# x@W's second half moved ahead of the edge counting, sums over relations before they are turned, and a shorter warm-up

## The chip, the cores and the metric

The kernel runs on one core of a Trainium2 chip. The metric is the device time of one execution in microseconds. The engines that matter are TensorE (PE: matrix products; PEld: loads of its stationary operand), VectorE (DVE), ScalarE (ACT), GpSimd (POOL) and SyncE (SP), which issues the transfers. Each works through its own list of instructions in order; between lists there are semaphores.

## What is computed

A graph of 625 nodes with 1024 features each and 20000 edges (source, destination, one of 8 relations) goes through two layers:

```
h   = x @ W                                           # attention layer
e   = exp(-leaky_relu(al[src] + ar[dst]))             # al = h @ a_l, ar = h @ a_r
x1  = layernorm(x + elu(sum_dst e * h[dst] / sum_dst e))
u   = x1 @ root + bias + sum_r mean_r(x1) @ weight[r] # relational layer, 8 relations
z   = [u, x1] @ w_gate + b_gate
out = layernorm(x1 + tanh(u) * z + x1 * (1 - z))
```

Both layers need, for each pair of nodes, how many edges of each relation lead from one to the other. The attention layer needs that count summed over the relations, and turned (its rows and columns exchanged). The kernel counts with products of one-hot matrices.

## The kernel before

Nodes lie in NT = 5 tiles of P = 128 (the last has 113), features in KT = 8 chunks of 128, and the output features in two halves of H2 = 512. Every fp32 product is made of three: high times high, low times high and high times low, where the high part is a rounded copy (ScalarE) and the low part the difference (VectorE or GpSimd). An item is such a triple for one chunk and one tile (`product_item`, lines 1161 to 1170).

**x@W.** For each half, 8 chunks x 5 tiles of items. A chunk of W comes into one of RING = 4 raw buffers (SP, `load_chunk`), ScalarE makes the high part (`split_chunk`, L532), VectorE the low part (`split_low`, L793). SP may overwrite a raw buffer when the low part is made, ScalarE a high part when TensorE has used it. x comes turned, in 8 chunks too (L358), and is split in the same way (L545, L805). TensorE begins with WARM = 26 products of a matrix of ones, 128 columns wide (L1188), then does all 8 chunks of half 0 with two small insertions for the edge ranges (L1192, L1197), and AHEAD = 2 chunks of half 1. The other 6 chunks are spread over the first SPREAD = 15 counting windows, two items each.

**Counting.** The edges are sorted by destination. There are 40 windows of 16 destinations; `window_limits` finds on the chip which edge tiles reach into a window. In one pass of a window VectorE builds five one-hot matrices (`hots`, L917) into five slots, and TensorE multiplies them with the one-hot of the sources in ten products (`counts`, L1244), into a pair of PSUM banks. Two products by zeros open a window (L1259) and one closes it (L1262). Then ScalarE copies the pair into `Cst` (`copy_window`, L566). Two of the 40 windows (1 and 10) have a second pass. There is one bank pair (5 and 6) at first, so that a window waits for the copy of the one before; when x@W has left its banks, from window TWINS on, banks 2 and 3 are a second pair in turn with the first.

Eight windows fill the counts of one destination tile j. They are written to DRAM (SP, `flush`) for the relational layer, and turned and summed for the attention layer in `turn_counts` (L1211): for each of the five source tiles, eight products, one per relation, with the 128 x 128 block of counts stationary and the identity moving, accumulated in PSUM. In the eight windows after tile j's, the first five do one source tile each. ScalarE copies the result to `att16` (L577).

**Other work set in windows.** VectorE: the low part of h's first half (`low_h`, L871), dots of h with a (L877), draining the second half of h in 15 pieces (`drain_h`), the attention values (`leaky` L893, `att_mult` L899, `att_low` L904). ScalarE: copies of h (L553, L555), `add_ar`, exp, high parts. TensorE: the broadcast of al (L1275), `att_h` for finished tiles (L1219 to L1221, six products per tile), `row_sums` (L1227, ten products of 2 columns). The window in which each is done follows from SPREAD: AL_W, E_W, MULT_W, `hp_w`.

**After the windows** TensorE does `att_h` for tile 3, `turn_counts` for tile 4 (40 products in a row), the rest of `att_h`, and goes on to the norm and the second layer; from here the change touches nothing.

Of the kernel before, what the change touches and what calls it, by code (L numbers as in the profile page):

```python
# [5 lines left out]
def gat_rgcn_kernel(nc, dst_cols, src_cols, type_cols, dst_units, xT, x, weights, a, bias, b_gate, counts_dram, out):  # L6
# [36 lines left out]
    PART_A = H2 // P  # L43
# [15 lines left out]
    with ctx:  # L59
# [51 lines left out]
        with ExitStack() as early:  # L111
            oh_s = sb("oh_s", [P, ALL_TILES * P], bf16, early)
            Cst = [None, sb("Cst1", [P, NT, R, P], f32r, early)]
            Cst[0] = sb("Cst0", [P, NT, R, P], f32r, early)
            lohi_row = sb("lohi_row", [1, WINDOWS], i32, early)
            zeros = sb("zeros", [P, P], bf16, early)
            with ExitStack() as setup:
                ints = sb("ints", [P, 3, TILES], i32, setup)
                src_tile = sb("src_tile", [P, TILES], i32, setup)
                src_in = sb("src_in", [P, TILES], i32, setup)  # L120
                src_h = sb("src_h", [P, ALL_TILES, 2], f16, setup)
                code_f = sb("code_f", [P, TILES], f32, setup)
# [12 lines left out]
            hot = sb("hot", [P, BODY * NP], bf16, early)  # L135
            with ExitStack() as dotting:
                a_bc = sb("a_bc", [P, 2 * D], f32, dotting)
            al_bc = sb("al_bc", [P, NP], f32, early)
            tmp = [sb(f"tmp{b}", [P, NP], f32, early) for b in range(2)]
            diag = tmp[0]  # L140
# [40 lines left out]
        def turn_blocks(part):  # L181
            return (0, PART_A) if part == 0 else (PART_A, NT)

# [30 lines left out]
        window_copied = sem("window_copied")  # L214
        turned = sem("turned")
# [76 lines left out]
        AHEAD = 2  # L292
        SPREAD = 15
        WARM = 26
# [5 lines left out]
        SPLIT_AT = {RING - 1: 0, RING: 2, RING + 1: 4, RING + 2: 6, RING + 3: 8}  # L300
# [11 lines left out]
        TWINS = AL_W + 1  # L312

        def window_bank(w):
            return 2 if w >= TWINS and (w - TWINS) % 2 == 0 else 5

# [14 lines left out]
        def _(sp):  # L331
# [23 lines left out]
            for k in range(KT):  # L355
                if k < RING:
                    load_chunk(0, k, first=True)
                sp.dma_start(xT_raw[:, k, :], xT[k * P:(k + 1) * P, :]).then_inc(xT_here[k], 16)  # L358
                if k == 2:
                    sp.dma_start(units_i[:, :], dst_units).then_inc(edges_here, 16)  # L360
                    sp.dma_start(ints[:, 0, :], dst_cols).then_inc(edges_here, 16)
                    sp.dma_start(ints[:, 1, :], src_cols).then_inc(edges_here, 16)
                    sp.dma_start(ints[:, 2, :], type_cols).then_inc(edges_here, 16)
            sp.dma_start(a_bc[:, :], a[0, :].partition_broadcast(P)).then_inc(a_here, 16)
            load_ahead(0)
# [155 lines left out]
        def _(act):  # L521
# [19 lines left out]
            for k in range(KT):  # L541
                if k < RING:
                    split_chunk(0, k, first=True)
                act.wait_ge(xT_here[k], 16)
                nc.scalar.copy(M_hi[0][:, k, 0:N], xT_raw[:, k, :]).then_inc(xT_hi_done, 1)  # L545
            for k in range(RING):
                split_chunk(0, k + RING)
# [9 lines left out]
            for t in range(NT):  # L557
                copy_h(0, t)

            def copy_window(w):  # L560
                j, v = divmod(w, PER)
                act.wait_ge(window_counted, w + 1)
                if v == 0 and j >= 2:
# [6 lines left out]
                               .rearrange("p b (q d) -> p b q d", d=WIN)).then_inc(window_copied, 1)  # L570

# [22 lines left out]
            for w in range(WINDOWS):  # L594
                copy_window(w)
                for k in range(RING - 1, KT):
                    if w == SPLIT_AT[k]:
                        split_chunk(1, k)
                if COPY_FROM + NT <= w < COPY_FROM + NT + RING:
                    split_chunk(SEG_Z, w - COPY_FROM - NT)  # L600
                for j in range(NT - 1):
                    for part in range(2):
                        if w == PER * (j + 1) + (PART_A - 1 if part == 0 else NT - 1):
# [16 lines left out]

            for part in range(2):
# [141 lines left out]
        def _(dve):  # L763
# [81 lines left out]
            lows(2)  # L845
            unit_limits()
            edge_keys()
            lows(3)
# [9 lines left out]
            for c in range(AHEAD):  # L858
                split_low(1, c)
                one_hots(4 + c)  # L860
            dve.wait_ge(lohi_turned, 1)
            v.tensor_copy(lohi_row[:, :], ps[0:1, 6 * H2:6 * H2 + WINDOWS]).then_inc(row_done, 1)
            for c in range(4 + AHEAD, KT):
                one_hots(c)
# [9 lines left out]
            def dot(half, lr, t, source, junk):  # L874
# [3 lines left out]
                                       ALU.mult, ALU.mult, accum_out=dots[r, at:at + 1]).then_inc(dot_done, 1)  # L878

# [42 lines left out]
            for w in range(WINDOWS):  # L922
# [4 lines left out]
                if w < RING - 1 - AHEAD:  # L927
                    split_low(1, AHEAD + w)
                for k in range(RING - 1, KT):
                    if w == SPLIT_AT[k] + 1:  # L930
                        split_low(1, k)
                if w < NT:
                    low_h(w)
                if NT <= w < 3 * NT:
                    t, lr = divmod(w - NT, 2)
                    if w == NT:
                        dve.wait_ge(a_here, 16)
                    else:
                        dve.wait_ge(dot_done, w - NT)
                    dot(0, lr, t, h_raw[0:rows(t), t, :], h_part(1, 1, NT - 1))  # L940
# [215 lines left out]
        def _(pe):  # L1156
# [38 lines left out]
            chunk_items(3, 4, 5, 6)  # L1195
# [8 lines left out]
            def turn_counts(j, part, blocks=None):  # L1204
# [46 lines left out]
            for w in range(WINDOWS):  # L1251
# [4 lines left out]
                if w == TWINS:  # L1256
# [10 lines left out]
                for j in range(NT - 1):  # L1267
                    m = w - PER * (j + 1)
                    if 0 <= m < NT:
                        turn_counts(j, 0 if m < PART_A else 1, (m,))  # L1270
# [213 lines left out]
```

## Time and profile before

| what | us |
|---|---|
| median of 3 runs (1004.27 to 1006.47) | 1005.56 |
| the profiled execution, its own time | 1005.25 |
| its span, from the first to the last instruction | 1003.40 |
| TensorE busy in the span | 990.5 |
| VectorE busy | 391.1 |
| ScalarE busy | 278.0 |
| GpSimd busy | 254.1 |

A row of the timeline has the start, the duration, the engine, the line, the operation with what it writes and reads, its shape, and a count where neighbours were merged; in brackets stands how long the engine was idle before it and what ended that. Matmuls overlap, so the cost of one in a row of many is the distance from one start to the next, not its duration.

### The profile page before, as it was taken

Reading aid. Unit: us, or ns where it says so; the run is one execution under the profiler, and the core shown is the slowest. Engines: PE = TensorE matmul, PEld = TensorE weight load, DVE = VectorE, ACT = ScalarE, POOL = GpSimd, SP = SyncE. Lnnn points to the kernel's source line nnn. Section 1 sums busy time; section 2 is a strip of 40 time slices with the busy share of each in tenths; the row PEclk is TensorE's granted clock in tenths of the full one; section 3 lists DMA queues with packets and bytes.
Section 4 is the critical chain, followed back from the end, with each engine's and each line's share of the span. In section 5 each row is a group of like instructions: output and inputs, shape, how many; then the busy total and the mean of one; then the engine's idle time right before and its main releaser. Section 6 shows DMA issues by size and latency. Waiting matters only on the chain.

```text
span 1003.4 us, 14843 instructions
## 1 busy us (share of the span) xinstructions
PE 990.5 (99%) x5272; PEld 836.8 (83%) x5272; DVE 391.1 (39%) x746; ACT 278.0 (28%) x477; POOL 254.1 (25%) x196
## 2 busy tenths in 40 slices
PE   9999999999999999999999999999999999999997
PEld 7777678878888888888988888988988888888886
DVE  6887973541430520430341232232232233112277
ACT  4332453761221221221221222212212212212332
POOL 0000002036423223223132142231231231326730
PEclk9999999999999999999999999999999999999999
DMA  7114557055311411321331131141051041212402
GB/s 262 53 57 124 150 146 249 1 202 164 117 45 43 139 54 43 117 73 42 107 84 42 68 120 35 31 159 41 12 170 42 21 159 42 73 43 74 137 1 102
DMA packets 69005, 91.42 MB, mean 91 GB/s; under 512 B 9396, under 2 KB 35475, under 8 KB 68838
## 3 DMA queue, kind: packets, MB, share of 16 engines
q1 hardware_dynamic: 68966, 90.90, 29.0%
q8 instruction: 24, 0.39, 0.2%
q14 instruction: 15, 0.12, 0.0%
HBM read 75.19 MB, written 15.69 MB: 91 GB/s over the span
## 4 chain that ended last, share of the span: by engine, by line
PE 95%; DVE 2%; ACT 1%; issue 0%; POOL 0%; DVEq 0%; ACTq 0%
PE ps L1164 21%; PE ps L1166 21%; PE ps L1165 21%; PE ps L1385 9%; PE ps L1384 9%; PE ps L1244 6%; PE ps L1211 2%; PE ps L1439 1%; PE ps L1440 1%; PE ps L1438 1%; PE ps L1219 1%; PE ps L1188 1%; PE ps L1221 1%; PE ps L1220 1%; PE ps L1373 0%
## 5 line engine op out<-in xcount | busy, mean ns | idle before, releaser
L457 POOL TENSOR_TENSOR w_lo<-w_raw,w_hi 128x512 fp32r<-128x512 f32 x168 | 217.3, 1298 | 707.3 <-ACT w_hi L532 548.6
L532 ACT CAST w_hi<-w_raw 128x512 fp32r<-128x512 f32 x184 | 114.8, 624 | 459.9 <-PE ps L1166 388.9
L1164 PE MATMUL ps<-w_hi,M_hi 128*128 128x512 f32 (+1 forms) x560 | 221.1, 395 | 0.1
L1166 PE MATMUL ps<-w_lo,M_hi 128*128 128x512 f32 (+1 forms) x560 | 219.0, 391 | 0.0
L1165 PE MATMUL ps<-w_hi,M_lo 128*128 128x512 f32 (+1 forms) x560 | 218.8, 391 | 0.0
L1038 DVE SCALAR_TENSOR_TENSOR u<-ps,scale,u 128x512 f32<-128x512 f32 (+1 forms) x90 | 66.4, 745 | 315.5 <-PE ps L1166 315.5
L1384 PE MATMUL ps<-C_hi,x_hi 128*128 128x320 f32 (+3 forms) x640 | 184.4, 306 | 0.0
L1385 PE MATMUL ps<-C_hi,x_lo 128*128 128x320 f32 (+3 forms) x640 | 184.3, 306 | 0.0
L1164 PE MATMUL ps<-w_hi,M 128*128 128x512 f32 (+1 forms) x360 | 140.3, 390 | 0.0
L1166 PE MATMUL ps<-w_lo,M 128*128 128x512 f32 (+1 forms) x360 | 140.2, 390 | 0.0
L1165 PE MATMUL ps<-w_hi,M 128*128 128x512 f32 (+1 forms) x360 | 140.2, 389 | 0.0
L1164 PEld LDWEIGHTS ps<-w_hi,M_hi 128*128 128x128 f32 (+1 forms) x560 | 104.3, 186 | 24.0 <-issue 0.6
L1166 PEld LDWEIGHTS ps<-w_lo,M_hi 128*128 128x128 f32 (+1 forms) x560 | 104.1, 186 | 23.7
L1165 PEld LDWEIGHTS ps<-w_hi,M_lo 128*128 128x128 f32 (+1 forms) x560 | 104.4, 186 | 22.5
L1384 PEld LDWEIGHTS ps<-C_hi,x_hi 128*128 128x128 f32 (+1 forms) x640 | 120.7, 189 | 0.9
L1385 PEld LDWEIGHTS ps<-C_hi,x_lo 128*128 128x128 f32 (+1 forms) x640 | 120.9, 189 | 0.3
L1166 PEld LDWEIGHTS ps<-w_lo,M 128*128 128x128 f32 (+1 forms) x360 | 66.7, 185 | 15.0
L1165 PEld LDWEIGHTS ps<-w_hi,M 128*128 128x128 f32 (+1 forms) x360 | 66.7, 185 | 14.7
L1164 PEld LDWEIGHTS ps<-w_hi,M 128*128 128x128 f32 (+1 forms) x360 | 66.7, 185 | 14.6
L917 DVE TENSOR_SCALAR hot<-table,key 128x640 bf16<-128x640 f16 x210 | 65.8, 383 | 19.8 <-PE ps L1244 17.9
L1244 PE MATMUL ps<-hot,oh_s 128*128 128x320 bf16 x420 | 63.8, 299 | 1.7 <-DVE hot L917 0.9
L1043 DVE TENSOR_REDUCE col_sum<-C_hi 128x640 f32<-128x3200 f32 x8 | 47.9, 5983 | 42.4 <-DMA C_hi<-C_dram 42.4
(169 smaller groups left out, 776.8 us busy)
## 6 DMA issues: line engine op xcount, KB each, us to landing
w_raw<-weights SPq DMA_DIRECT2D x184, 256.0 KB, 2.8
C_dram<-Cst SPq DMA_DIRECT2D x25, 512.0 KB, 6.0
C_hi<-C_dram SPq DMA_DIRECT2D x8, 1600.0 KB, 6.8
z<-b_gate SPq DMA_DIRECT2D x5, 512.0 KB, 9.7
u<-bias SPq DMA_DIRECT2D x5, 512.0 KB, 7.4
xT_raw<-xT SPq DMA_DIRECT2D x8, 312.5 KB, 6.7
u<-x SPq DMA_DIRECT2D x4, 512.0 KB, 5.0
last_raw<-weights SPq DMA_DIRECT2D x8, 256.0 KB, 5.9
```

The costliest lines, as they stand in the source:

```text
L457: pool.tensor_tensor(w_lo[k % RING][:, :], w_raw[k % RING][:, :], w_hi[k % RING][:, :].bitcast(f32), ALU.subtract).then_inc(w_lo_done, 1)
L532: nc.scalar.copy(w_hi[k % RING][:, :], w_raw[k % RING][:, :]).then_inc(w_hi_done, 1)
L917: v.tensor_scalar(hot[:, s * NP:(s + 1) * NP], table[:, :], float(WIN * w), key[:, ds(tile + s, 1)], ALU.add, ALU.is_equal).then_inc(built ...
L1038: v.scalar_tensor_tensor(u[r, t, half * H2:(half + 1) * H2], bank(t, rows(t)), scale[odd][r, t:t + 1], u[r, t, half * H2:(half + 1) * H2], ...
L1043: v.tensor_reduce(col_sum[:, :], C_hi[:, :, :].bitcast(f32).rearrange("p m n -> p n m"), X, ALU.add)\
L1164: mm(o, lhs_hi[:, k, c], w_hi[k % RING][:, :], start=opens, stop=False)
L1165: mm(o, lhs_lo[:, k, c], w_hi[k % RING][:, :], start=False, stop=False)
L1166: last = mm(o, lhs_hi[:, k, c], w_lo[k % RING][:, :], start=False, stop=closes_)
L1211: last = mm(bank(turn_bank(j, part), c0=(m - m0) * P, c=P), Cst[j % 2][:, m, r, :], ident_r[:, :], start=r == 0, stop=r == R - 1)
L1244: last = mm(bank(window_bank(w) + c, c=SPLIT), oh_s[:, ds(edge + s * P, P)], hot[:, s * NP + c * SPLIT:s * NP + (c + 1) * SPLIT], start=Fa ...
L1384: mm(o, x1_hi[r, m, f], C_hi[r, m, c0:c0 + cn], start=m == 0, stop=False)
L1385: last = mm(o, x1_lo[r, m, f], C_hi[r, m, c0:c0 + cn], start=False, stop=m == NT - 1)
```

## The change

- **Warm-up:** WARM goes from 26 to 8; each product is now 512 columns wide (the ones broadcast four times).
- **Start of x@W:** chunks 0 and 1 of half 0 are done in rounds: high x high for all five tiles, then low x high, then high x low, each round waiting only for the part that it needs. SP sends the edge lists after chunk 3 (before: 2), x's chunks 4 to 7 behind W's chunks 4 to 7 (before: ahead), and chunks 0 to 3 of half 1 after `a`. ScalarE's order follows. VectorE makes the lows of chunk 3 before `unit_limits` and `edge_keys`; TensorE does L1192 after chunk 3 (before: 2).
- **Half 1 ahead:** AHEAD goes from 2 to 5 chunks, SPREAD from 15 to 7 windows (15 items). ScalarE's splits of half 1 all stand before the windows. VectorE does all five `low_h`, three low parts and seven dots after window 0's one-hots, and the other three dots after windows 1 to 3. As everything that follows from SPREAD, draining, dots, al and the attention values come eight windows earlier at first, and the second bank pair from window 16 (before: 23).
- **Sums, then turns:** `turn_counts` is replaced by `sum_counts` and `turn_sums`. A sum has the identity stationary and the counts of three (or two) source tiles moving, 384 (or 256) columns, eight products for eight relations. ScalarE copies it to the new `all_r`, and three (or two) products turn it. The four steps stand in the windows 0 to 3 after a tile's.
- **After the windows:** `att_h(1, 0)` stands first, then the sums of tile 4, turns between `att_h(1, 1)`, then the rest.

```diff
-    PART_A = H2 // P
+    PART_S = (NT + 1) // 2
+            all_r = sb("all_r", [P, PART_S * P], f32r, early)
...
-        AHEAD = 2
-        SPREAD = 15
-        WARM = 26
+        AHEAD = 5
+        SPREAD = 7
+        DOTS_AHEAD = 7
+        WARM = 8
-        TWINS = AL_W + 1
+        TWINS = AL_W + 2
-            return 2 if w >= TWINS and (w - TWINS) % 2 == 0 else 5
+            return 2 if w >= TWINS and (WINDOWS - w) % 2 == 0 else 5
...
             for k in range(KT):
-                if k < RING:
-                    load_chunk(0, k, first=True)
+                load_chunk(0, k, first=k < RING)
                 sp.dma_start(xT_raw[:, k, :], xT[k * P:(k + 1) * P, :]).then_inc(xT_here[k], 16)
-                if k == 2:
+                if k == RING - 1:
...
+            def copy_summed(j, part):
+                m0, m1 = turn_blocks(part)
+                act.wait_ge(summed, 2 * j + part + 1)
+                act.wait_ge(turned, 2 * j + part)
+                nc.scalar.copy(all_r[:, 0:(m1 - m0) * P], bank(turn_bank(j, part), c=(m1 - m0) * P)).then_inc(summed_read, 1)
...
-                        if w == PER * (j + 1) + (PART_A - 1 if part == 0 else NT - 1):
+                        if w == PER * (j + 1) + 2 * part:
+                            copy_summed(j, part)
+                        if w == PER * (j + 1) + 2 * part + 1:
                             copy_turned(j, part)
...
             lows(2)
+            lows(3)
             unit_limits()
             edge_keys()
-            lows(3)
...
-                if w < RING - 1 - AHEAD:
-                    split_low(1, AHEAD + w)
...
+                if w == 0:
+                    split_low(1, AHEAD)
+                    for t in range(NT):
+                        low_h(t)
+                    split_low(1, AHEAD + 1)
+                    dve.wait_ge(a_here, 16)
+                    for n in range(DOTS_AHEAD):
+                        dot_raw(n)
+                    split_low(1, AHEAD + 2)
+                elif w <= 2 * NT - DOTS_AHEAD:
+                    dot_raw(DOTS_AHEAD + w - 1)
...
+            def chunk_rounds(k):
+                cols = [slice(t * P, t * P + rows(t)) for t in range(NT)]
+                outs = [bank(xw_bank(t), rows(t)) for t in range(NT)]
+                pe.wait_ge(xT_hi_done, k + 1)
+                pe.wait_ge(w_hi_done, k + 1)
+                for t in range(NT):
+                    if k == 0:
+                        pe.wait_ge(u_drained, t + 1)
+                    mm(outs[t], M_hi[0][:, k, cols[t]], w_hi[k][:, :], start=k == 0, stop=False)
+                pe.wait_ge(xT_lo_done, k + 1)
+                for t in range(NT):
+                    mm(outs[t], M_lo[0][:, k, cols[t]], w_hi[k][:, :], start=False, stop=False)
+                pe.wait_ge(w_lo_done, k + 1)
+                for t in range(NT):
+                    last = mm(outs[t], M_hi[0][:, k, cols[t]], w_lo[k][:, :], start=False, stop=False)
+                last.then_inc(w_used, 1)
...
             for _ in range(WARM):
-                mm(bank(6, c=P), ones_r[:, :], ones_r[:, :], start=True, stop=True)
-            chunk_items(0, 1, 2)
+                mm(bank(6).rearrange("p (a b) -> p a b", b=P), ones_r[:, :],
+                   ones_r[:, :].unsqueeze(1).broadcast_to([P, H2 // P, P]), start=True, stop=True)
+            chunk_rounds(0)
+            chunk_rounds(1)
+            chunk_items(2)
+            chunk_items(3)
...
-            def turn_counts(j, part, blocks=None):
+            def sum_counts(j, part):
                 m0, m1 = turn_blocks(part)
                 pe.wait_ge(window_copied, PER * (j + 1) + 1)
                 if turn_bank(j, part) == 4:
                     pe.wait_ge(turned_read, 2 * j + part)
-                for m in blocks or range(m0, m1):
-                    for r in range(R):
-                        last = mm(bank(turn_bank(j, part), c0=(m - m0) * P, c=P), Cst[j % 2][:, m, r, :], ident_r[:, :],
-                                  start=r == 0, stop=r == R - 1)
-                if m == m1 - 1:
-                    last.then_inc(turned, 1)
+                o = bank(turn_bank(j, part), c=(m1 - m0) * P).rearrange("p (m n) -> p m n", n=P)
+                for r in range(R):
+                    last = mm(o, ident_r[:, :], Cst[j % 2][:, m0:m1, r, :], start=r == 0, stop=r == R - 1)
+                last.then_inc(summed, 1)
+
+            def turn_sums(j, part):
+                m0, m1 = turn_blocks(part)
+                pe.wait_ge(summed_read, 2 * j + part + 1)
+                for m in range(m1 - m0):
+                    last = mm(bank(turn_bank(j, part), c0=m * P, c=P), all_r[:, m * P:(m + 1) * P], ident_r[:, :], start=True, stop=True)
+                last.then_inc(turned, 1)
...
             E = NT - 1
-            pe.wait_ge(attT_lo_done, E)
+            pe.wait_ge(window_copied, WINDOWS)
             for half in range(2):
-                att_h(0, E - 1, half)
+                att_h(1, 0, half)
             for part in range(2):
-                turn_counts(E, part)
-            for d in range(E):
+                sum_counts(E, part)
+            for part in range(2):
+                att_h(1, 1, part)
+                turn_sums(E, part)
+            for d in range(2, E - 1):
                 for half in range(2):
                     att_h(1, d, half)
+            pe.wait_ge(attT_lo_done, E)
+            for t in range(2):
+                for half in range(2):
+                    att_h(t, E - 1, half)
```

## Rows read from the trace of the kernel before

**Rows 1.** The page: busy time, share of the span and instructions.

```profile
PE 990.5 (99%) x5272; PEld 836.8 (83%) x5272; DVE 391.1 (39%) x746; ACT 278.0 (28%) x477; POOL 254.1 (25%) x196
```

**Rows 2.** Busy time by stretch (stretch, length, engines; clock, DMA share, GB/s).

```profile
44.50:160.70 116.20, 112.34 (x843) 85.87 (x842) 94.20 (x278) 47.27 (x76) 0.00 (x0) 1.00 0.41 122
...
97.60:119.10 21.50, 19.21 (x151) 14.12 (x152) 21.17 (x69) 10.13 (x18) 0.00 (x0) 1.00 0.43 123
```

**Rows 3.** The timeline of the first 13 us.

```profile
1.54 5.78 PE L1188 MATMUL ps<-ones_r 128*128 128x128 f32 x26 [1.54 <-DVE ones_r L775]
...
4.27 0.72 ACT L545 CAST M_hi<-xT_raw 128x625 fp32r<-128x625 f32 x1 [0.32 <-DMA xT_raw<-xT]
...
5.82 0.68 DVE L793 TENSOR_TENSOR w_lo<-w_raw,w_hi 128x512 fp32r<-128x512 f32 x1
...
7.65 0.63 PE L1165 MATMUL ps<-w_hi,M_lo 128*128 128x512 f32 x1
...
11.06 0.50 PE L1164 MATMUL ps<-w_hi,M_hi 128*128 128x512 f32 x1
...
12.55 0.39 PE L1164 MATMUL ps<-w_hi,M_hi 128*128 128x512 f32 x1
...
12.78 0.39 PE L1165 MATMUL ps<-w_hi,M_lo 128*128 128x512 f32 x1
```

**Rows 4.** The timeline from 44 to 76 us, windows with two items each.

```profile
51.71 1.52 PE L1244 MATMUL ps<-hot,oh_s 128*128 128x320 bf16 x10
...
54.62 1.52 PE L1244 MATMUL ps<-hot,oh_s 128*128 128x320 bf16 x10
```

**Rows 5.** The timeline from 97 to 105 us, one bank pair.

```profile
97.85 1.53 PE L1244 MATMUL ps<-hot,oh_s 128*128 128x320 bf16 x10
...
99.45 0.69 ACT L566 CAST Cst<-ps 128x640 fp32r<-128x640 f32 x1 [1.45 <-PE ps L1262]
...
100.48 1.53 PE L1244 MATMUL ps<-hot,oh_s 128*128 128x320 bf16 x10
...
103.19 0.69 DVE L877 SCALAR_TENSOR_TENSOR M_lo<-ps,a_bc 128x512 fp32r<-128x512 f32 x1
...
103.80 0.69 DVE L877 SCALAR_TENSOR_TENSOR M_lo<-ps,a_bc 128x512 fp32r<-128x512 f32 x1
```

**Rows 6.** The timeline from 119 to 136.9 us, two bank pairs.

```profile
119.09 1.52 PE L1244 MATMUL ps<-hot,oh_s 128*128 128x320 bf16 x10
...
121.47 1.52 PE L1244 MATMUL ps<-hot,oh_s 128*128 128x320 bf16 x10
...
129.29 0.82 DVE L899 SCALAR_TENSOR_TENSOR tmp<-tmp,att 128x640 f32<-128x640 f32 x1
130.03 3.26 DVE L917 TENSOR_SCALAR hot<-table,key 128x640 bf16<-128x640 f16 x10
...
131.14 1.52 PE L1244 MATMUL ps<-hot,oh_s 128*128 128x320 bf16 x10
...
132.92 1.53 PE L1244 MATMUL ps<-hot,oh_s 128*128 128x320 bf16 x10 [0.17 <-issue]
133.20 0.82 DVE L899 SCALAR_TENSOR_TENSOR tmp<-tmp,att 128x640 f32<-128x640 f32 x1
...
135.19 1.63 PE L1244 MATMUL ps<-hot,oh_s 128*128 128x320 bf16 x10 [0.59 <-DVE hot L917]
```

**Rows 7.** The timeline from 158 to 168 us, after the last window.

```profile
161.18 0.50 PE L1219 MATMUL ps<-M,M_hi 128*128 128x512 f32 x1 [0.35 <-DVE M_lo L904]
...
162.67 4.58 PE L1211 MATMUL ps<-ident,Cst 128*128 128x128 f32 x40
...
167.09 0.45 PE L1219 MATMUL ps<-M,M_hi 128*128 128x512 f32 x1
```

**Rows 8.** The timeline from 286 to 288.5 us, products of 320 columns.

```profile
286.03 0.31 PE L1384 MATMUL ps<-C_hi,x_hi 128*128 128x320 f32 x1
286.18 0.30 PE L1385 MATMUL ps<-C_hi,x_lo 128*128 128x320 f32 x1
```

More of the change, by code:

```diff
@@ L181, in turn_blocks @@
         def turn_blocks(part):
-            return (0, PART_A) if part == 0 else (PART_A, NT)
+            return (0, PART_S) if part == 0 else (PART_S, NT)
         def hp_pair(t):
@@ L214, in gat_rgcn_kernel @@
         window_copied = sem("window_copied")
+        summed = sem("summed")
+        summed_read = sem("summed_read")
         turned = sem("turned")
@@ L298, in items @@
             return [divmod(i, NT) for i in range(lo, hi)]
-        SPLIT_AT = {RING - 1: 0, RING: 2, RING + 1: 4, RING + 2: 6, RING + 3: 8}
         COPY_FROM = SPREAD - 1
@@ L364, in _ @@
             sp.dma_start(a_bc[:, :], a[0, :].partition_broadcast(P)).then_inc(a_here, 16)
-            load_ahead(0)
+            for k in range(RING):
+                load_chunk(1, k)
             load_ahead(1)
@@ L541, in _ @@
             for k in range(KT):
-                if k < RING:
-                    split_chunk(0, k, first=True)
+                split_chunk(0, k, first=k < RING)
                 act.wait_ge(xT_here[k], 16)
                 nc.scalar.copy(M_hi[0][:, k, 0:N], xT_raw[:, k, :]).then_inc(xT_hi_done, 1)
-            for k in range(RING):
-                split_chunk(0, k + RING)
             for k in range(RING - 1):
@@ L558, in _ @@
                 copy_h(0, t)
+            for k in range(RING - 1, KT):
+                split_chunk(1, k)
             def copy_window(w):
@@ L595, in _ @@
                 copy_window(w)
-                for k in range(RING - 1, KT):
-                    if w == SPLIT_AT[k]:
-                        split_chunk(1, k)
                 if COPY_FROM + NT <= w < COPY_FROM + NT + RING:
@@ L619, in _ @@
                         att_high(j)
+            for part in range(2):
+                copy_summed(NT - 1, part)
             for part in range(2):
@@ L859, in _ @@
                 split_low(1, c)
-                one_hots(4 + c)
+                if 4 + c < KT:
+                    one_hots(4 + c)
             dve.wait_ge(lohi_turned, 1)
             v.tensor_copy(lohi_row[:, :], ps[0:1, 6 * H2:6 * H2 + WINDOWS]).then_inc(row_done, 1)
-            for c in range(4 + AHEAD, KT):
-                one_hots(c)
             dve.wait_ge(row_done, 1)
@@ L878, in dot, with dot_raw @@
                                        ALU.mult, ALU.mult, accum_out=dots[r, at:at + 1]).then_inc(dot_done, 1)
+            def dot_raw(n):
+                t, lr = divmod(n, 2)
+                if n > 0:
+                    dve.wait_ge(dot_done, n)
+                dot(0, lr, t, h_raw[0:rows(t), t, :], h_part(1, 1, NT - 1))
             def drain_h(t, piece):
@@ L926, in _ @@
                     hots(w)
-                if w < RING - 1 - AHEAD:
-                    split_low(1, AHEAD + w)
[L929 to L940, printed above, removed]
+                if w == 0:
[9 more added lines that the diff above has]
+                    dot_raw(DOTS_AHEAD + w - 1)
                 if SPREAD <= w < AL_W:
@@ L1194, in _ @@
             last.then_inc(units_bcast, 1)
-            chunk_items(3, 4, 5, 6)
+            chunk_items(4, 5, 6)
             pe.wait_ge(lohi_done, 1)
@@ L1255, in _ @@
                 pe.wait_ge(window_copied, last_in_pair(w) + 2)
-                if w == TWINS:
+                if w == TWINS + (WINDOWS - TWINS) % 2:
                     pe.wait_ge(u_drained, 2 * NT + 4)
@@ L1267, in _ @@
                 for j in range(NT - 1):
-                    m = w - PER * (j + 1)
-                    if 0 <= m < NT:
-                        turn_counts(j, 0 if m < PART_A else 1, (m,))
+                    for part in range(2):
+                        if w == PER * (j + 1) + 2 * part:
+                            sum_counts(j, part)
+                        if w == PER * (j + 1) + 2 * part + 1:
+                            turn_sums(j, part)
                 if w == AL_W + 1:
@@ L1293, in _ @@
             E = NT - 1
-            pe.wait_ge(attT_lo_done, E)
+            pe.wait_ge(window_copied, WINDOWS)
             for half in range(2):
-                att_h(0, E - 1, half)
+                att_h(1, 0, half)
             for part in range(2):
-                turn_counts(E, part)
-            for d in range(E):
+                sum_counts(E, part)
+            for part in range(2):
+                att_h(1, 1, part)
+                turn_sums(E, part)
+            for d in range(2, E - 1):
                 for half in range(2):
                     att_h(1, d, half)
+            pe.wait_ge(attT_lo_done, E)
+            for t in range(2):
+                for half in range(2):
+                    att_h(t, E - 1, half)
             row_sums(E - 1)
```

## The prediction

> **What bounds the kernel now.** I read the page's busy line first, then the busy time by stretch, then the timeline of the first 170 us. TensorE is busy for 99% of the span [rows 1], so a change pays only where it takes TensorE time away, and costs wherever it makes TensorE wait. The stretch to look at is the counting, 40 windows from 44.5 to 160.7 us. In its 116.2 us TensorE is busy for 112.3 and VectorE for 94.2; where the x@W filler is used up (97.6 to 119.1 us) VectorE is at 21.2 of 21.5 us and TensorE idles 2.3 [rows 2]. So counting has two bounds close together: TensorE leads with the filler, without it VectorE and the copy out of PSUM take over.
>
> The profiled execution took 1005.25 us, span 1003.40 and 1.85 around it. The sum is made against 1005.25, which is 0.31 below the median of the runs, 1005.56.
>
> **Start.** The warm-up is 26 products from 1.54 us, 5.78 us long, so x@W starts at 7.32, though the first high part is there at 4.27 + 0.72 = 4.99 [rows 3]. The new warm-up is 8 products of 512 columns. A product of that width is at half clock 3.41 / 8 = 0.426 us (8 pitches from 7.65 to 11.06), so it ends at 1.54 + 3.4 = 4.95 and x@W starts at 5.1: 2.2 us earlier. The rounds by operand serve this: five products need high parts alone, the low part of w is done at 6.5 us [rows 3], five products of 0.43 use the low part of x before it.
>
> The clock decides the rest. The column of granted clock says 1.00 throughout, so its level is read off the pitch: 0.426 us (1.2 GHz) until the product at 11.06, 0.23 afterwards (2.4 GHz) [rows 3]. Nine x@W products start at the low level, each 0.2 dearer: 1.8 us. During 26 narrow products the clock did not rise; it rose behind ten wide ones. If wide products are what it answers to, eight of those ten are now warm-up, and two x@W products are dear: 0.4. That adds 1.4, together 3.6. If it rises at 11.2 us as before, 6.1 / 0.426 = 14 products are dear, 2.8 instead of 1.8, and the start gains 2.2 - 1.0 = 1.2. With none dear it gains 4.0.
>
> By the Trainium skill (TensorE: Matmul & The Clock Gate, Part 1: The HAM clock gate) the engine starts throttled, sustained activity opens the gate, and the note there counts time, not products. Read so, narrow products would warm as well as wide ones, and the rise would stay where it is: that is the first rival's 1.2. The 26 narrow products without a rise [rows 3] speak against it; no row here shows wide warm-up products.
>
> With a faster start VectorE must feed sooner: it now does the limits and keys after chunk 3 instead of chunk 2, and SyncE sends the edge lists behind chunk 3, then x's chunks 4 to 7 and `a`, each queued behind w's chunk, which waits for a low part four chunks earlier. Each stays over a chunk ahead (15 products, 3.45 us), but by less; I allow 0.2, at most one low part, 0.7 [rows 3]. Start: **3.4** gained.
>
> **Chunks moved ahead.** 45 products of 0.23 more before counting: 10.35 us [rows 3]. VectorE's lows of h, seven dots and three low parts (15 instructions of 0.61 [rows 5]) now run beside them, after window 0's one-hots; their last input comes with the end of chunk 3, 3.4 us before counting, so they hide. ScalarE's splits of chunks 3 to 7 stand behind its ten copies of h, still ahead of use.
>
> **Counting, window by window.** The prices. A window with eight short turn products takes 121.47 - 119.09 = 2.38 [rows 6]; these cost 4.42 / 40 = 0.11 each [rows 7], 0.93 with the switch, so a window alone 1.45. With two x@W items: 54.62 - 51.71 = 2.91 [rows 4]. With one pair of count banks the next window waits for ScalarE's copy, 0.69: 100.48 - 97.85 = 2.63, with the eight turns hidden in it [rows 5]. VectorE needs 3.17 / 2 = 1.58 per pass (five one-hots, 133.20 being 3.17 after 130.03), 0.61 per drain or dot, 0.74 per attention step [rows 5, 6]. In windows with no filler TensorE lately took 1.78 and 2.27 [rows 6].
>
> A sum product is 384 or 256 columns wide. No row has these: 320 columns take 0.147 [rows 8], 512 take 0.23, so 384 lies between and by the line at 0.175; 256 lies between 0.11 and 0.147, I take 0.118, nearest the 320. One tile then needs 8 x 0.175 + 8 x 0.118 = 2.34, its five turns 0.55: 2.9 instead of 4.4. Bounds: 2.3 and 3.6.
>
> - Windows 0 to 6 (15 items): six of 2.91, one with three items 3.6, a second pass 1.4: 22.5 us.
> - Windows 7 to 15, still one bank pair: 9 x 2.63, a second pass 1.4, the wide sum of window 8 0.3, three drains and the diagonals 1.0: 26.4. VectorE has two drains per window, 1.58 + 1.22 = 2.8, no better than the copy. Here the turns' saving is worth nothing: turns were hidden behind the copy already.
> - Windows 16 to 19, two pairs: 4 x 1.45 plus a tile's 2.9 and 0.2 of switching: 8.9. Windows 20 to 23: VectorE's four passes and four attention steps, 9.3, then an att product group of six (1.4), less the 0.7 (half a pass) that it can be ahead: 10.0. Windows 24 to 26: 3 x 1.45 plus a tile's 2.9 without its last two turns, 2.7, an att group 1.4 and two row sums of ten short products, 1.1 each: 10.7; groups and row sums are only moved. Windows 32 to 34 the same with one row sum: 9.6. The near-empty ones, 27 to 31 and 35 to 39: ten at 1.72 (between 1.45 and the 1.78 seen) and two pairs of turns, 0.4: 17.6.
> - Sum: 22.5 + 26.4 + 8.9 + 10.0 + 10.7 + 9.6 + 17.6 = **105.7**.
>
> Before it was 116.2. So counting shortens by 10.5, of which 10.35 was put ahead: **0.1** gained, nearly nothing. TensorE has some 6 us less to do there by the turns, and waits that much longer.
>
> **New waits.** ScalarE's copy of a sum waits for TensorE's sum; behind it stand the next window's copy and, in windows 8 and 10, a copy of h. The sum ends before the next window's counts do, so the copy is not late. TensorE's turns wait for that copy one window on, with the next window's counts behind them; again a window's time lies between.
>
> **Tail.** Now TensorE idles 0.35 us for the last low part, then turns 40 products in 4.42, bare [rows 7]. Afterwards an att group stands first, covering the last copy, and the sums and turns take 2.9 + 0.1. Gain 1.4 + 0.35 = **1.8**; bounds 0.8 and 2.5. Behind it TensorE's work is the same and it follows without idling, so the gain lasts.
>
> **Sum.** 3.4 + 0.1 + 1.8 = 5.3; 1005.25 - 5.3 = **1000.0 us**, the clock early and the windows as computed. Own range 997 (the ten near-empty windows at 1.45, 2.7 less) to 1001.9 (sums at 3.4 us a tile, 0.5 more for the four tiles whose sums lie bare).
>
> **Rivals.**
> 1. *The clock rises at 11.2 us as now.* Start 1.2 instead of 3.4: 1002.2. For: the same instant may not depend on the products. Against: [rows 3].
> 2. *Slower: near-empty windows fall back to the copy's 2.63.* Eleven windows (17, 19, 27 to 31, 35 to 38) have almost no filler and a two-bank pair to hide the copy. If ScalarE, now with ten more copies and the exp chain packed closer, copies late, each costs 2.63 as in [rows 5], 0.9 more: 11 x 0.9 = 10, and 1010. It turns the sign from 5.3 / 11 = 0.48 us per window. For: one such window took 2.27 [rows 6]. Against: that wait is laid to VectorE's one-hots, and the one before took 1.78.
> 3. *No change: they take the 2.27 seen.* 11 x 0.55 = 6.0: 1006.0.
>
> **Chances.** Forecast 0.56 (997 to 1001.9), rival 1 0.24 (to 1003.5), rival 3 0.12, rival 2 0.08. A measurement of this kernel tells about 0.2% (2 us) from no change. Faster by more: forecast and rival 1, 0.80; within: 0.13; slower: 0.07. The range takes the forecast and rival 1, 997 to 1003.6.
>
> **What would show it.** Start: first x@W product near 5.1 us, pitch 0.23 from about 6 us (rival 1: from 11). Counting starts near 51.5 us and lasts 105.7; windows 7 to 15 at 2.6 to 2.8 with a wait for the copy; 384 columns at a pitch of 0.175. After the last window no idle on the low part and some 3.0 us for sums and turns. I am wrong if counting lasts under 103 or over 110 us, if x@W before it waits, or if TensorE idles behind 165 us, where I count on nothing changing.

## The result and the profile after

| | us |
|---|---|
| before, median of 5 runs (1004.27 to 1006.47) | 1004.95 |
| after, median of 5 runs (1000.74 to 1001.18) | 1000.95 |
| ratio, 95% interval | 0.9958 [0.9943, 0.9973] |
| profiled execution: before, after | 1005.25, 1000.90 |
| its span: before, after | 1003.40, 998.8 |

The median fell by 4.0 us and the profiled time by 4.35; 5.3 was forecast. (Two more runs of the kernel before moved its median from 1005.56 to 1004.95.) Below are the lines of after that answer to those of before. The busy line of the page, against [rows 1]: TensorE has 113 products and 9.1 us less to do.

```profile
PE 981.4 (98%) x5159; PEld 823.9 (82%) x5159; DVE 391.7 (39%) x746; ACT 281.1 (28%) x487; POOL 255.0 (26%) x196
```

Busy time by stretch (length, then PE, PEld, DVE, ACT, POOL, granted clock, DMA share, GB/s): all 40 windows, then windows 7 to 15. Against [rows 2] counting is 9.4 us shorter, but TensorE now idles 8.7 us in it instead of 3.9, most of them (5.4) in windows 7 to 15, where VectorE is busy for 24.8 of 26.5 us.

```profile
51.27:158.05 106.78, 98.05 (x722) 70.54 (x721) 85.58 (x258) 47.30 (x79) 0.00 (x0) 1.00 0.41 121
73.70:100.20 26.50, 21.10 (x156) 14.01 (x156) 24.84 (x79) 11.77 (x21) 0.00 (x0) 1.00 0.35 100
```

The timeline of the first 13 us, against [rows 3]. Each row of x5 is one round of a chunk. From one round to the next it is 1.66, then 1.16 us: 0.33 and 0.23 per product, so the engine reaches the full clock about 6.2 us, with two or three products of x@W dear (at 0.43 instead of 0.23 us). The third chunk, chunk 2, follows at 12.51.

```profile
1.54 3.75 PE L1216 MATMUL ps<-ones_r 128*128 128x512 f32 x8 [1.54 <-DVE ones_r L784]
...
5.08 1.82 PE L1205 MATMUL ps<-w_hi,M_hi 128*128 128x512 f32 x5
...
6.74 1.32 PE L1208 MATMUL ps<-w_hi,M_lo 128*128 128x512 f32 x5
...
7.90 1.33 PE L1211 MATMUL ps<-w_lo,M_hi 128*128 128x512 f32 x5
...
12.51 0.39 PE L1175 MATMUL ps<-w_hi,M_hi 128*128 128x512 f32 x1
```

The timeline after the last window, TensorE alone, against [rows 7]. The idle time for the last low part is gone. Sixteen sums take 159.54 to 161.90, 2.36 us, and three turns 0.28, where 40 turns took 4.42.

```profile
159.54 2.52 PE L1243 MATMUL ps<-Cst,ident 128*128 128x384 f32 x16
161.90 0.40 PE L1256 MATMUL ps<-M,M_hi 128*128 128x512 f32 x1
...
162.60 0.44 PE L1250 MATMUL ps<-ident,all_r 128*128 128x128 f32 x3
162.88 0.45 PE L1256 MATMUL ps<-M,M_hi 128*128 128x512 f32 x1
```

The windows themselves, from the first count of one to the first count of the next, in the groups of the prediction:

| windows | forecast | measured |
|---|---|---|
| 0 to 6 | 22.5 | 22.50 |
| 7 to 15 | 26.4 | 26.41 |
| 16 to 19 | 8.9 | 10.04 |
| 20 to 23 | 10.0 | 9.40 |
| 24 to 26 | 10.7 | 10.72 |
| 32 to 34 | 9.6 | 9.72 |
| 27 to 31 and 35 to 39 | 17.6 | 17.99 |
| all | 105.7 | 106.78 |

### The profile page after: what moved, and what is told of

Same layout as the page of the kernel before. It is cut to its first block, busy times and chain, and to the rows that moved or that the text cites. A ratio compares the mean times of both kernels' runs of the same rounds, so it can differ in the third digit from the quotient of the medians.

```text
span 998.8 us, 14624 instructions
## 1 busy us (share of the span) xinstructions
PE 981.4 (98%) x5159; PEld 823.9 (82%) x5159; DVE 391.7 (39%) x746; ACT 281.1 (28%) x487; POOL 255.0 (26%) x196
## 4 chain that ended last, share of the span: by engine, by line
PE 98%; DVE 1%; issue 1%; ACT 0%; POOL 0%; DVEq 0%; ACTq 0%
PE ps L1175 21%; PE ps L1177 21%; PE ps L1176 21%; PE ps L1431 9%; PE ps L1430 9%; PE ps L1281 6%; PE ps L1243 1%; PE ps L1256 1%; PE ps L1257 1%; PE ps L1258 1%; PE ps L1486 1%; PE ps L1485 1%; PE ps L1484 1%; PE ps L1264 1%; PE ps L1328 0%
## 5 line engine op out<-in xcount | busy, mean ns | idle before, releaser
L1175 PE MATMUL ps<-w_hi,M_hi 128*128 128x512 f32 (+1 forms) x550 | 215.6, 392 | 0.1
L1177 PE MATMUL ps<-w_lo,M_hi 128*128 128x512 f32 (+1 forms) x550 | 214.3, 390 | 0.0
L1176 PE MATMUL ps<-w_hi,M_lo 128*128 128x512 f32 (+1 forms) x550 | 214.2, 389 | 0.0
L1175 PEld LDWEIGHTS ps<-w_hi,M_hi 128*128 128x128 f32 (+1 forms) x550 | 101.9, 185 | 23.5 <-issue 0.6
L1177 PEld LDWEIGHTS ps<-w_lo,M_hi 128*128 128x128 f32 (+1 forms) x550 | 101.8, 185 | 23.0
L1176 PEld LDWEIGHTS ps<-w_hi,M_lo 128*128 128x128 f32 (+1 forms) x550 | 101.9, 185 | 22.3
L931 DVE TENSOR_SCALAR hot<-table,key 128x640 bf16<-128x640 f16 x210 | 65.7, 381 | 21.3 <-PE ps L1281 19.1
L1281 PE MATMUL ps<-hot,oh_s 128*128 128x320 bf16 x420 | 64.0, 299 | 3.2 <-DVE hot L931 1.3
```

What stands on the lines that cost most here:

```text
L931: v.tensor_scalar(hot[:, s * NP:(s + 1) * NP], table[:, :], float(WIN * w), key[:, ds(tile + s, 1)], ALU.add, ALU.is_equal).then_inc(built ...
L1175: mm(o, lhs_hi[:, k, c], w_hi[k % RING][:, :], start=opens, stop=False)
L1176: mm(o, lhs_lo[:, k, c], w_hi[k % RING][:, :], start=False, stop=False)
L1177: last = mm(o, lhs_hi[:, k, c], w_lo[k % RING][:, :], start=False, stop=closes_)
L1281: last = mm(bank(window_bank(w) + c, c=SPLIT), oh_s[:, ds(edge + s * P, P)], hot[:, s * NP + c * SPLIT:s * NP + (c + 1) * SPLIT], start=Fa ...
```

## The experiments

Three questions were open. Which part of the change brings what? What holds windows 7 to 15? And where does the missing microsecond of windows 16 to 19 go? The kernels are the changed kernel with the edit shown; `...` marks lines left out.

### The warm-up: width or time

```diff
-        WARM = 8
+        WARM = 16
...
-                mm(bank(6).rearrange("p (a b) -> p a b", b=P), ones_r[:, :],
-                   ones_r[:, :].unsqueeze(1).broadcast_to([P, H2 // P, P]), start=True, stop=True)
+                mm(bank(6, c=P), ones_r[:, :], ones_r[:, :], start=True, stop=True)
```

This is narrow16, 16 products of 128 columns, as long as the wide warm-up; narrow26 has the 26 of the kernel before.

> The changed kernel with 16 narrow warm-up products (128 columns, 0.222 us each, 3.55 us) in place of 8 wide ones (3.4 us); the rest as in the changed kernel. Theory (wide products bring the clock up): x@W starts at 5.1 us as in the changed kernel, but at the low level until some ten wide products have run, to about 9.3 us; counting starts at 52.8 instead of 51.3 us and the kernel takes 1.6 us more, 1002.5. Rival (any product counts, or the time alone): the pitch falls to 0.23 near 6.2 us as in the changed kernel, counting starts at 51.3, 1000.9.

> The changed kernel with the warm-up of the kernel before (26 products of 128 columns instead of 8 of 512); nothing else differs. Theory (the rise of the granted clock goes with what TensorE did before it, and narrow products do not bring it): x@W starts at about 7.3 us as in the kernel before, its first chunk stays at the low level until about 11, and counting starts at about 54.8 us instead of 51.3, 3.5 us later; the run takes about 1004.4 us. Rival (the clock rises at about 8 to 9 here too): counting starts 1.2 to 2.2 us later, the run takes 1002 to 1003 us.

narrow16 took 1002.38 us (1001.07 to 1002.48), ratio to before 0.9967 [0.9954, 0.998]; narrow26 1003.55 us (1002.93 to 1004.46), 0.9984 [0.9975, 0.9993], beside 1000.77 for the changed kernel on the same chip. The timeline of narrow16's first 16 us, TensorE:

```profile
1.54 3.65 PE L1216 MATMUL ps<-ones_r 128*128 128x128 f32 x16 [1.54 <-DVE ones_r L784]
5.18 2.50 PE L1205 MATMUL ps<-w_hi,M_hi 128*128 128x512 f32 x5
7.48 2.33 PE L1208 MATMUL ps<-w_hi,M_lo 128*128 128x512 f32 x5
9.61 1.79 PE L1211 MATMUL ps<-w_lo,M_hi 128*128 128x512 f32 x5
11.24 1.30 PE L1205 MATMUL ps<-w_hi,M_hi 128*128 128x512 f32 x5
```

and of narrow26's:

```profile
1.54 5.78 PE L1216 MATMUL ps<-ones_r 128*128 128x128 f32 x26 [1.54 <-DVE ones_r L784]
7.11 2.44 PE L1205 MATMUL ps<-w_hi,M_hi 128*128 128x512 f32 x5
9.35 2.01 PE L1208 MATMUL ps<-w_hi,M_lo 128*128 128x512 f32 x5
11.21 1.33 PE L1211 MATMUL ps<-w_lo,M_hi 128*128 128x512 f32 x5
```

narrow16's warm-up fills the same time as the wide one (3.65 against 3.75 us) and lets x@W begin as early. Yet its first two rounds take 2.30 and 2.13 us, 0.43 to 0.46 per product, the low level, and the pitch falls to 0.23 only in the third, after 10 us: the cost is 1.4 us by the medians (of two groups of runs) and 2.1 at the start of counting (53.40 against 51.27). In narrow26 x@W begins 2 us later as well and is low until its second round; counting starts at 54.53, 3.6 us after that of the changed kernel beside it (50.93), and the median is 2.8 us longer. For narrow26 the theory came near with the start of counting (54.8) and was 0.9 us too long with the time (1004.4). So the warm-up gains 2.8 to 3.6 us, of which the width of the products has a part of its own. By the Trainium skill (TensorE: Matmul & The Clock Gate, Part 1: The HAM clock gate) the budget is time and not a number of products. These runs differ from that: 16 narrow products over 3.65 us and 26 over 5.78 us left x@W's second round slow as well (2.13 and 1.86 us), while behind 8 wide ones over 3.75 us it took 1.14 to 1.30 in the eight executions in which x@W did not have to wait.

### The sums undone

```diff
-                        if w == PER * (j + 1) + 2 * part:
-                            sum_counts(j, part)
-                        if w == PER * (j + 1) + 2 * part + 1:
-                            turn_sums(j, part)
+                    m = w - PER * (j + 1)
+                    if 0 <= m < NT:
+                        turn_counts(j, 0 if m < PART_A else 1, (m,))
...
+                turn_counts(E, part)
```

> The changed kernel with turn_counts as before (counts stationary, 40 products of 128 columns per tile, five windows per tile) in place of sums and turns; order after the windows as changed. Theory (what the sums save lies bare in windows 16 on and after the last window): counting about 2 us longer, the stretch after it 1.5 us longer, 3.5 us in all, 1004.4. Rival (in the windows it all turns into waits): only the 1.5 us after the windows, 1002.4.

1004.0 us (1003.67 to 1004.47), ratio 0.9989 [0.998, 0.9998]: by the medians, of two groups of runs, the sums are worth 3.0 us (3.5 expected). Where, the busy time of its counting says:

```profile
52.20:160.30 108.10, 102.43 (x797) 77.59 (x797) 85.78 (x258) 44.67 (x71) 0.00 (x0) 1.00 0.39 112
```

With the old turns TensorE is busy 4.4 us more in the windows (102.43 against 98.05), but the windows are only 1.3 longer (108.10 against 106.78; 2 was expected). By groups: the near-empty windows 27 to 31 and 35 to 39 take 19.99 us instead of 17.99, while windows 7 to 23 take 45.21 instead of 45.85; there the wide sums cost a little, since the turns lay hidden. After the windows the sums gain another 1.55 us (842.3 from the last close to the end of the span, against 840.75), where nothing covers them. A saving on the engine that is 98% busy pays in full only where that engine sets the pace.

### The placing of x@W

```diff
-        AHEAD = 5
-        SPREAD = 7
+        AHEAD = 2
+        SPREAD = 15
...
+                for k in SPLIT_AT:
+                    if w == SPLIT_AT[k]:
+                        split_chunk(1, k)
```

This is old_spread, the old placing with the rest of the change; ahead3 has AHEAD 3 and SPREAD 12.

> The changed kernel with two chunks of the second half ahead and six spread over 15 windows as before, and VectorE's and ScalarE's lists for that as before; sums, warm-up, rounds and the end as changed. Theory (x@W is worth more as a cover for the waits in the windows than ahead of them): counting starts at 41 us and lasts 113.6 us, its end 2.2 to 2.5 us earlier than in the changed kernel, 998.6. Rival (moving it ahead relieves VectorE and pays): its end 1 us or more later, 1002 or more. If neither, within 0.5 us of 1000.9.

> Between the two: three chunks ahead, five spread over 12 windows (25 items), lows of h and dots spread over windows 0 to 11; sums, warm-up, rounds and the end as changed. Theory (every window up to 11 is covered by two items, attention steps still come seven windows earlier than with 15): the end of counting 3.4 us earlier than in the changed kernel, 997.5. Rival (moving ahead pays): between the changed kernel and old_spread, but slower than the changed kernel, over 1001.

> The earlier kernel with the old placing of x@W (two chunks ahead of counting, 15 spread over the windows) and the rest of the change, run again beside the changed kernel on one chip. Theory (the extra x@W ahead of counting costs 10.3 us and shortens the windows by less than that, 7 to 8): 2 to 3 us under the changed kernel, about 998.4 us against 1001.0. Rival (what was seen was a difference between chips or executions): within 0.5 us of the changed kernel.

> The changed kernel itself, on the same chip as the two others of this group, to be compared with them. Expected 1001 us, 0.4 % under the kernel before; the instant at which the second chunk of x@W starts is expected between 12.3 and 13.5 us, as it was in the other kernels with the wide warm-up.

| chunks ahead | us (range) | ratio to before, interval |
|---|---|---|
| 2 (old_spread) | 998.38 (997.77 to 999.83) | 0.9930 [0.9917, 0.9944] |
| 2 (old_spread2) | 998.33 (998.0 to 999.62) | 0.9934 [0.992, 0.9947] |
| 3 (ahead3) | 999.25 (998.71 to 999.67) | 0.9939 [0.9925, 0.9952] |
| 5 (after) | 1000.95 (1000.74 to 1001.18) | 0.9958 [0.9943, 0.9973] |
| 5 (after2) | 1000.77 (1000.12 to 1000.9) | 0.9953 [0.9939, 0.9967] |

Of the three placings, fewer chunks ahead is faster; two chunks beat the changed kernel by 2.4 us on one chip, and the kernel before by 6.9. For ahead3 the sign was right and the size missed: it was expected at 997.5, faster still than two; why it is not stays open. In after2 the third chunk (called the second in what was expected) began at 12.16, ahead of the expected 12.3 to 13.5. The counting of old_spread2:

```profile
41.66:155.75 114.09, 107.35 (x767) 79.33 (x767) 93.94 (x278) 50.11 (x84) 0.00 (x0) 1.00 0.44 129
```

Counting starts 9.3 us earlier than in after2 (41.66 against 50.93, though its third chunk began 0.9 us later, 13.10 against 12.16) and lasts 7.5 us longer (114.09 against 106.58). The 45 products are 10.3 us of bare TensorE time ahead of the windows. Inside them they lie partly beside the wait for ScalarE's copy: a window with two items takes 2.92, one without 2.62 in windows 7 to 15, so the two items, 1.4 us of TensorE, cost 0.3 there. TensorE's idle time in counting is 6.7 us against 8.7.

### What holds windows 7 to 15

```diff
-            return t if t < NT - 1 else 7
+            return (2, 3, 0, 1, 7)[t]
...
-        TWINS = AL_W + 2
+        TWINS = SPREAD + 3
...
-                    dot(1, piece, t, o, M_lo[0][:, piece, 0:H2])
+                    dve.sem_inc(dot_done, 1)
```

The first two edits, with a wait moved to match, are banks: half 1's tiles lie in other PSUM banks, so that the second pair of count banks is there from window 10. The third is nodots: ten dots of h are left out on VectorE, so that its output, and that of banks_nodots, which has all three, is not the right one; they serve for their times.

> The changed kernel with the x@W banks of tiles 0, 1 exchanged for those of tiles 2, 3, so that banks 2 and 3 are drained by window 9 and the second pair of count banks serves from window 10 instead of 16. It takes away the wait for ScalarE's copy in windows 10 to 15. Theory (two bounds lie close together there, the copy's 2.63 us and VectorE's pass with two drains, 1.52 + 1.22 = 2.74): windows 7 to 15 take 25.5 to 26.4 us instead of 26.4, a gain of at most 1. Rival (the copy alone is the bound): windows 10 to 15 at 1.7 to 1.9, a gain of 4 to 5 us.

> The changed kernel without the ten dots of h's second half in PSUM (the semaphore is raised in their place; al and ar then lack that half): 6.1 us of VectorE's 0.61 each gone from windows 7 to 13. Theory (two close bounds): windows 7 to 12 stay at 2.6 for the copy, 13 to 15 lose some 0.8 us, so 25.5 us for windows 7 to 15. Rival (VectorE alone is the bound there): 4 to 6 us less.

> Both: second pair of banks from window 10, and without the ten dots (al and ar lack that half). Theory (two close bounds): only now the windows 10 to 15 shrink, to VectorE's 1.5 to 1.9 or TensorE's 1.7: 4 to 5 us less for windows 7 to 15, about 22 us. Where either bound were alone, this would be no more than the better of the two runs before.

One run each: 1000.93, 1000.67 and 998.09 us, beside 1004.26 for the kernel before. Windows 7 to 15 take 26.41 us in the changed kernel, 26.11, 25.73 and 23.63 in these. TensorE's longest waits in all the windows (who waited, for whom, us in total, times, the longest) for the changed kernel:

```profile
PE ps L1296 <- ACT Cst L568: 4.2, 6, 0.8
PE ps L1281 <- DVE hot L931: 1.3, 3, 0.6
```

for banks:

```profile
PE ps L1281 <- DVE hot L931: 3.3, 6, 1.1
PE ps L1296 <- issue: 2.2, 6, 0.4
PE ps L1296 <- ACT Cst L568: 0.8, 1, 0.8
```

for nodots:

```profile
PE ps L1296 <- ACT Cst L568: 4.2, 6, 0.8
PE ps L1281 <- DVE hot L931: 1.0, 2, 0.6
```

for banks_nodots:

```profile
PE ps L1296 <- issue: 1.9, 7, 0.4
PE ps L1281 <- DVE hot L931: 1.2, 3, 0.5
PE ps L1296 <- ACT Cst L568: 0.8, 1, 0.8
```

A second bank pair takes the wait for the copy from 4.2 to 0.8, and the wait for the one-hots grows from 1.3 to 3.3 in its place. Less work on VectorE alone leaves the copy's 4.2 as it is. Alone the two shorten the stretch by 0.3 and 0.7 us, together by 2.8, with windows 11 to 13 at 2.02 to 2.08. That is the picture of two bounds that stand close together; it was expected at 22 us and came out at 23.6. What fills the rest was not taken apart.

### Where a window with little in it loses time

Windows 16 to 19 were forecast at 8.9 and took 10.04. The timeline there (TensorE: L1281 the counts, L1243 sums, L1250 turns, L1296 the opening zeros; ScalarE: L578 the copy of a sum, for which the turns wait):

```profile
101.57 1.64 PE L1243 MATMUL ps<-Cst,ident 128*128 128x384 f32 x8
...
103.05 0.20 PE L1296 MATMUL ps<-zeros 128*128 128x2 bf16 x2
...
103.11 1.52 PE L1281 MATMUL ps<-hot,oh_s 128*128 128x320 bf16 x10
...
103.24 0.48 ACT L578 CAST all_r<-ps 128x384 fp32r<-128x384 f32 x1 [0.78 <-PE ps L1243]
...
104.50 0.53 PE L1250 MATMUL ps<-ident,all_r 128*128 128x128 f32 x3
...
105.05 0.19 PE L1296 MATMUL ps<-zeros 128*128 128x2 bf16 x2
...
105.35 1.53 PE L1281 MATMUL ps<-hot,oh_s 128*128 128x320 bf16 x10
...
107.97 0.37 ACT L578 CAST all_r<-ps 128x256 fp32r<-128x256 f32 x1 [0.33 <-PE ps L1243]
...
109.23 0.42 PE L1250 MATMUL ps<-ident,all_r 128*128 128x128 f32 x2
...
109.92 0.19 PE L1296 MATMUL ps<-zeros 128*128 128x2 bf16 x2 [0.27 <-issue]
...
110.22 1.53 PE L1281 MATMUL ps<-hot,oh_s 128*128 128x320 bf16 x10
```

Behind the eight sums (1.48 us, 0.185 each) the next window opens at once: zeros at 103.05, counts at 103.11. Behind three turns (0.28 us of work) the zeros come 0.55 us after the first turn and the counts 0.30 after the zeros; behind two turns (0.2) it is 0.69 and 0.30. That is 0.5 and 0.7 us in which TensorE has nothing to do, and the profile names no releaser but issue.

Few turns alone do not bring this. Window 27 ends with the same two turns and takes 1.71 us, where window 19 takes 2.38:

```profile
129.44 0.37 ACT L578 CAST all_r<-ps 128x256 fp32r<-128x256 f32 x1 [0.34 <-PE ps L1243]
...
131.72 0.42 PE L1250 MATMUL ps<-ident,all_r 128*128 128x128 f32 x2
...
131.98 0.20 PE L1296 MATMUL ps<-zeros 128*128 128x2 bf16 x2
...
132.05 1.52 PE L1281 MATMUL ps<-hot,oh_s 128*128 128x320 bf16 x10
```

What differs is when ScalarE's copy of the sum is ready: 0.8 and 0.9 us before the turns in windows 17 and 19, 1.9 us in window 27, where ten products of row sums stand between the sum and the next window. Window 35 is as 27. In windows 17 and 19 the next zeros come 1.3 and 1.6 us after the end of that copy. So a late copy, which does not delay the turns themselves, may still hold up what stands behind them in TensorE's list. No run moved the copy; this is read from the trace and not tested.

If the idle time in windows without turns too is time that TensorE's own list needs to open a window, some more products in the queue must fit into it for nothing:

```diff
+                if w in (28, 29, 30, 36, 37, 38):
+                    for _ in range(4):
+                        mm(bank(SUM_BANK, c0=2 * P, c=P), ident_r[:, :], ident_r[:, :], ...)
```

> The changed kernel with four more short products (identity by identity, 128 columns, 0.11 us each, into columns of bank 7 that nobody reads) after the counts of windows 28, 29, 30, 36, 37 and 38, which have no filler. Theory (a window without filler lies bare to TensorE's own sequencing, some 0.3 us between its opening products and its counts, which queued products would cover): these windows get 0 to 0.2 us longer, counting 0 to 1.0 us. Rival (TensorE's array is busy throughout, or VectorE has nothing to spare): 6 x 0.45 = 2.7 us longer.

One run: 1000.81 us. (Bank 7 also gathers the row sums, and the output of this kernel is not the right one; it serves for its time.) Window 28 in the changed kernel, with nothing but counts, and VectorE's one-hots (L931) for it, five per window, and for the next windows:

```profile
130.92 1.57 DVE L931 TENSOR_SCALAR hot<-table,key 128x640 bf16<-128x640 f16 x5 [1.95 <-PE ps L1281]
...
132.89 3.27 DVE L931 TENSOR_SCALAR hot<-table,key 128x640 bf16<-128x640 f16 x10 [0.40 <-PE ps L1281]
...
133.40 0.17 PE L1299 MATMUL ps<-zeros 128*128 128x2 bf16 x1
...
133.47 0.19 PE L1296 MATMUL ps<-zeros 128*128 128x2 bf16 x2
...
133.78 1.53 PE L1281 MATMUL ps<-hot,oh_s 128*128 128x320 bf16 x10
...
136.08 0.82 DVE L913 SCALAR_TENSOR_TENSOR tmp<-tmp,att 128x640 f32<-128x640 f32 x1
```

and window 28 with four products more:

```profile
133.35 0.64 PE L1312 MATMUL ps<-ident 128*128 128x128 f32 x4
133.83 0.20 PE L1296 MATMUL ps<-zeros 128*128 128x2 bf16 x2
133.90 1.52 PE L1281 MATMUL ps<-hot,oh_s 128*128 128x320 bf16 x10
```

With products in between the counts follow the zeros by 0.07 us instead of 0.31. The window itself is 0.2 us longer for 0.45 us of work, but window 31 gives 0.39 back: windows 28 to 31 take 7.66 us in both kernels, though 12 products were added. Windows 36 to 38 take 5.79 instead of 5.54. In all, 24 products, 2.7 us of TensorE, cost 0.25. So this time is there and is no product's.

The rows show what it starts from: VectorE's last one-hot. Window 28's ends at 132.49; the next zeros start 0.98 us later, the next counts 1.29. In windows 29, 30 and 31 the two lags are 0.97 to 0.99 and 1.28 to 1.33, and they are 0.98 and 1.32 in window 31 of the kernel with the added products. VectorE is busy for 6.86 of the 7.00 us from 132.89 to 139.89, so it sets the pace there, with this lag behind it; the 2.26 us of window 31 follow from the attention step (136.08) ahead of its one-hots. Added products would cost nothing under such a pace too: the rival's case "VectorE has nothing to spare" would not have cost 2.7 us, so the run rules out only that TensorE's products fill the window. That the lag is the issuing of the window's instructions is what the profile's word suggests and is not shown.

## Why the prediction was right, and where a term was off

| term | forecast | measured, from the profiled executions |
|---|---|---|
| start | 3.4 | 44.51 + 10.35 - 51.27 = 3.6 |
| chunks ahead against shorter windows | 0.1 | 116.15 - 106.78 - 10.35 = -1.0 |
| tail | 1.8 | 842.74 - 840.75 = 2.0 |
| around the span | 0 | 1.85 - 2.10 = -0.25 |
| sum | 5.3 | 4.35 |

- **Start.** x@W begins at 5.08 (5.1 forecast), two or three products are dear (two), the clock is up early; narrow16 and narrow26 show that the wide products do it. Rival 1 is out for these runs, though the instant of the rise moves (below). No wait stands before x@W or in it in this execution. The margin is thin: in old_turns and old_spread, which load in the same order, the first round waited 0.32 and 0.60 us for the high part of x.
- **Windows 0 to 15 and 24 to 26, 32 to 34**, where rows of before gave the prices, came out within 0.12 us a group. The wait for the copy in windows 7 to 15 was named, with VectorE's 2.8 close behind; banks and nodots show both.
- **The step that was mis-sized: windows 16 to 19**, 10.04 instead of 8.9. The products were priced well (384 columns 0.185 against 0.175, 256 columns 1.04 / 8 = 0.13 against 0.118, a tile's sums after the windows 2.36 against 2.34); the sums make 0.2 of the 1.14. The rest, about 1.0, is TensorE's bare time behind the turns of windows 17 and 19, 1.2 where 0.2 was allowed for switching. The price of a window alone, 1.45, had been worked out from a window with eight turn products queued behind it [rows 6], and no such time is bare there. The paragraph on new waits looked only at whether the turns would have to wait for ScalarE's copy; they do not, but what stands behind them starts late. In windows 27 and 35, with two turns each and the copy ready earlier, nothing is bare. The near-empty windows had been given 1.72, and are at 1.71 to 1.97, with only window 31 at 2.26 and window 39 at 1.37. So rivals 2 and 3 are out as a rule. Rival 3's 2.27 returns in window 17 (2.24) and, behind VectorE's one-hots as in [rows 6], in window 31.
- **Windows 20 to 23** were 0.6 shorter than forecast, and the ten near-empty ones 0.4 longer. The two nearly cancel.
- **Tail.** The new order gains 842.74 - 842.3 = 0.4 (0.35 forecast), the sums 1.55 (1.4). Nothing idles behind.
- **What the sum hid.** "Nearly nothing" for the chunks moved ahead was the net of the move and of the sums in the windows. Apart they are about -2.4 by the medians of one chip, and +1.3. With the warm-up's 2.8 and the sums' 3.0 (1.3 of it in the windows) the parts make 3.4 of the 4.0 to 4.5 measured; the rest, the order of the tail and of the first loads, was not run alone.

## What to carry to other kernels

Price a stage with the work that will lie beside its instructions, not with what lay there before: behind two or three turns whose copy was ready late, 0.5 to 0.7 us lay bare that had been hidden behind eight. When the profile says only issue, measure from the end of the last thing that the engine's list had to wait for, on whichever engine. Work that has a wait to lie beside is best left there; moved out in front it costs its whole length, even if the stage behind gets shorter. And where two waits are within a tenth or two of each other, remove both in one experiment before calling either of them free.

## What was not expected of the hardware

The instant at which the clock rises is not fixed. Ten profiled executions have the same eight wide products from 1.54 us. In eight of them x@W starts at 5.08 to 5.13, yet the second round of its first chunk starts anywhere from 6.37 to 7.42 us and the third chunk from 12.16 to 13.16: 6.37 and 12.16 in one execution of the changed kernel, 6.74 and 12.51 in the other, 7.27 and 13.10 in old_spread2. The two that waited for the high part of x began at 5.61 and 5.89 and came to the third chunk at 13.44 and 14.57. This is worth about a microsecond from run to run, and agrees with the Trainium skill's remark (TensorE: Matmul & The Clock Gate, Part 1: The HAM clock gate) that the number of products at the low level varies between runs of one kernel. With 128-column products the rise came after 10 us in each of the three executions (of the kernel before, narrow16 and narrow26).
